# Silu of the gate product in place of tanh and two products, in a two-layer scan and expert kernel

**Trace summary.** One profiled execution on the slowest core, in us unless ns is written; L12 is line 12 of the kernel. 1 busy time (PEld: TensorE's weight loads), 2 busy tenths in 40 slices (PEclk: granted clock), 3 DMA queues, 4 the chain that ended last, 5 costly groups with the idle time before them and its releaser, 6 DMA issues.

```text
span 700.2 us, 6917 instructions
## 1 busy us (share of the span) xinstructions
PE 576.2 (82%) x1838; PEld 269.2 (38%) x1838; DVE 486.1 (69%) x612; ACT 343.1 (49%) x562; POOL 319.9 (46%) x317
## 2 busy tenths in 40 slices
PE   0009929989999949999999999889799808999997
PEld 0004404434444314454545454434344303444442
DVE  4997997999947393999999897011011037999983
ACT  5534635536522313554545463334244328888871
POOL 4773643745534742445454545224133077564200
PEclk9999959999999979999999999999899958999999
DMA  4752442342302455223635377588564075898565
GB/s 154 252 167 81 161 165 89 120 152 92 105 15 100 172 209 215 86 75 118 244 105 209 135 272 259 148 269 244 151 146 105 31 112 98 129 181 148 134 147 135
DMA packets 76837, 103.82 MB, mean 148 GB/s; under 512 B 45440, under 2 KB 45568, under 8 KB 73344
## 3 DMA queue, kind: packets, MB, share of 16 engines
q1 hardware_dynamic: 60624, 66.93, 31.1%
q0 software_dynamic: 9408, 24.12, 14.8%
q10 hardware_dynamic: 6768, 12.32, 5.2%
HBM read 72.43 MB, written 20.71 MB: 133 GB/s over the span
## 4 chain that ended last, share of the span: by engine, by line
PE 49%; issue 15%; DVE 13%; DMA 11%; POOL 8%; ACT 3%; SPq 1%; POOLq 0%; DVEq 0%; ACTq 0%
PE bank L954 19%; PE bank L984 9%; DMA wexp<-in_expert_w_dram 8%; PE bank L1017 7%; PE bank L1026 6%; PE bank L852 3%; PE bank L880 2%; DVE fwd L1057 2%; POOL both L509 2%; DVE fwd L1060 2%; POOL slot_rows L536 2%; POOL both L515 2%; DVE both L1076 2%; DVE region L1095 1%; DVE both L1066 1%
## 5 line engine op out<-in xcount | busy, mean ns | idle before, releaser
L954 PE MATMUL bank<-wexp,work 128*128 x368 | 169.3, 604 | 13.4 <-DMA wexp<-in_expert_w_dram 13.3
L498 POOL TENSOR_TENSOR src<-src,kT 128x512 f32<-128x512 f32 x32 | 41.8, 1305 | 156.2 <-ACT src L623 143.2
L1076 DVE RECIPROCAL both<-both 128x512 f32<-128x512 f32 x32 | 107.1, 3346 | 0.2
L954 PEld LDWEIGHTS bank<-wexp,work 128*128 128x128 f32 x368 | 69.2, 194 | 94.8 <-issue 94.8
L1102 DVE SCALAR_TENSOR_TENSOR work<-work,bank 128x512 f32<-128x512 f32 x39 | 26.7, 684 | 96.7 <-ACT work L641 96.5
L984 PE MATMUL bank<-wexp,work 128*128 x184 | 82.8, 593 | 1.4 <-ACT work L681 1.4
L880 PE MATMUL bank<-wexp,region 128*128 128x512 f32 x128 | 59.8, 613 | 11.2 <-DVE region L1119 9.4
L641 ACT ACTIVATE work<-bank 128x512 f32<-128x512 f32 x39 | 23.3, 596 | 89.0 <-PE bank L954 53.1
L891 PE MATMUL bank<-region,rw 128*32 128x512 f32 x32 | 6.5, 899 | 69.7 <-DVE region L1095 69.7
L1017 PE MATMUL bank<-region,wexp 128*128 128x512 bf16 x256 | 60.3, 389 | 4.2 <-DMA wexp<-wexp 2.6
L919 PE MATMUL bank<-region,wexp 128*128 128x512 f32 x128 | 63.4, 641 | 0.0
(11 more groups left out here) (144 smaller groups left out, 975.6 us busy)
## 6 DMA issues: line engine op xcount, KB each, us to landing
wexp<-in_expert_w_dram SPq DMA_DIRECT2D x24, 1024.0 KB, 8.3
slot_rows<-work SPq DMA_DIRECT2D x24, 256.0 KB, 3.5
work<-slot_rows ACTq DMA_DIRECT2D x23, 256.0 KB, 2.7
slot_out<-work ACTq DMA_DIRECT2D x23, 256.0 KB, 4.5
kT<-in_ft_dram SPq DMA_DIRECT2D x20, 256.0 KB, 2.6
tx<-in_xt_dram SPq DMA_DIRECT2D x16, 256.0 KB, 2.7
work<-in_w1t_dram SPq DMA_DIRECT2D x16, 256.0 KB, 2.8
work<-in_w2t_dram SPq DMA_DIRECT2D x16, 256.0 KB, 3.3
```

The costliest lines, as they stand in the source:

```text
L498: g.tensor_tensor(out=src[:, 1], in0=src[:, 0], in1=kT[:, p], op=ALU.mult).then_inc(s_pre, 1)
L954: last = mm(ps[:, :], xeT[:, s % 2, k, :], wexp[:, bass.ds(at + (m_ * KC + k) * F, F)], start=k == 0, stop=k == KC - 1)
L1076: v_.reciprocal(h_den, h_den).then_inc(s_rec, 1)
```

**Old kernel.**

| what | value |
|---|---|
| median time | 705.72 us (700.89 to 707.06) |
| profiled execution's own time | 701.95 us |
| its span | 700.2 us |
| mean granted TensorE clock | 0.956 of full speed |
| TensorE matmul busy | 576.2 us (82%) |
| VectorE busy | 486.1 us (69%), of it 155.1 of the 190 us from 60 to 250 us, 147.4 of the 170 us from 250 to 420 us |
| ScalarE busy | 343.1 us (49%), of it 86.1 and 79.3 us in the same stretches |
| GpSimd busy | 319.9 us (46%) |

**Computes.**

```python
logits = x @ router_w
expert_idx = jnp.argmax(logits, axis=-1)
score = jax.nn.sigmoid(jnp.max(logits, axis=-1))
xs = x * score[:, None]
for e in range(n_experts):
    m = (expert_idx == e)[:, None]
    xe = jnp.where(m, xs, 0.0)
    h = jax.nn.silu(xe @ gate_w[e]) * (xe @ up_w[e])
    out = out + jnp.where(m, h @ down_w[e], 0.0)
shared = jax.nn.silu(x @ shared_gate_w) * (x @ shared_up_w) @ shared_down_w
```

**Patch.** ScalarE applies Silu to the gate product and writes one of two buffers; VectorE multiplies it by the up product in one instruction. The product between the scans and the reciprocal (`gate_t`) is gone with its semaphore. The gate bank on TensorE comes free after Silu, no longer after VectorE's first product.

```diff
-        gtanh = work[:, 0, :]
-        gt1 = work[:, 1, :]
+        gsilu = [work[:, 0, :], work[:, 1, :]]
...
-            def gate_tanh(k):
+            def gate_silu(k):
                 act.wait_ge(s_g, k + 1)
-                if k:
-                    act.wait_ge(s_gt, k)
-                a_(gtanh, GPS[k % 2][:, :], ACT.Tanh, scale=0.5).then_inc(s_tanh, 1)
+                if k >= 2:
+                    act.wait_ge(s_h, k - 1)
+                a_(gsilu[k % 2], GPS[k % 2][:, :], ACT.Silu).then_inc(s_silu, 1)
...
                 if k >= 2:
-                    pe.wait_ge(s_gt, k - 1)
+                    pe.wait_ge(s_silu, k - 1)
...
-                pe.wait_ge(s_gt, NT + s - 1)
+                pe.wait_ge(s_silu, NT + s - 1)
...
-            def gate_t(k):
-                dve.wait_ge(s_tanh, k + 1)
-                if k:
-                    dve.wait_ge(s_h, k)
-                v_.scalar_tensor_tensor(out=gt1, in0=gtanh, scalar=1.0, in1=GPS[k % 2][:, :],
-                                        op0=ALU.add, op1=ALU.mult).then_inc(s_gt, 1)
-
             def hidden(k):
                 b, c, s = k // 4, k % 4, k - NT
-                dve.wait_ge(s_gt, k + 1)
+                dve.wait_ge(s_silu, k + 1)
                 dve.wait_ge(s_u, k + 1)
...
-                v_.scalar_tensor_tensor(out=dst, in0=gt1, scalar=0.5, in1=UPS[k % 2 if s < 0 else 0][:, :],
-                                        op0=ALU.mult, op1=ALU.mult).then_inc(s_h, 1)
+                v_.tensor_tensor(out=dst, in0=gsilu[k % 2], in1=UPS[k % 2 if s < 0 else 0][:, :],
+                                 op=ALU.mult).then_inc(s_h, 1)
...
                 if n is not None:
                     scans(n)
-                if s + 1 < NS:
-                    gate_t(NT + s + 1)
                 if n is not None:
                     invert(n)
                 if s + 1 < NS:
                     hidden(NT + s + 1)
```

More of the change, by code:

```diff
@@ L232, in build @@
         s_u = sem("s_u")
-        s_tanh = sem("s_tanh")
+        s_silu = sem("s_silu")
         s_h = sem("s_h")
-        s_gt = sem("s_gt")
         s_down = sem("s_down")
@@ L734, in _ @@
                 if 0 <= k < NT:
-                    gate_tanh(k)
+                    gate_silu(k)
                 if z == NCH + 3:
@@ L761, in _ @@
                     a_(wq[:, :, 1:2], wq[:, :, 0:1], ACT.Sqrt).then_inc(s_sq, 1)
-            gate_tanh(NT)
+            gate_silu(NT)
             for s in range(NS):
@@ L770, in _ @@
                 if s + 1 < NS:
-                    gate_tanh(NT + s + 1)
+                    gate_silu(NT + s + 1)
                 for j in ratios_of(s):
@@ L1152, in _ @@
                     scans(n)
-                if 0 <= k < NT:
-                    gate_t(k)
                 if n is not None:
@@ L1181, in _ @@
                     v_.tensor_scalar(w(6), w(5), 1.0 / 127.0, None, ALU.mult).then_inc(s_rms, 1)
-            gate_t(NT)
             hidden(NT)
```

**Effect.** The edit cost 1.7% of the run time.

The kernel after the change takes 717.23 us (median of four, 713.67 to 725.4) against 703.65 us before: ratio 1.0174, 95% interval 1.0098 to 1.025. The 703.65 us are the median of the three times given ahead of the prediction and a fourth. One of the four times here (725.4 us) and three in the experiments come from executions in a slower state at a lower granted clock; medians and ranges hold them, ratios leave them out. The profiled execution took 717.61 us, its span is 715.9 us (700.2 before).

A forecast was written before the change was run, and what follows sets the result against it. The prediction took TensorE to bound the kernel, with a loop through ScalarE, GpSimd and VectorE about as fast. It summed 705.7 + 2 (stage A) + 5 (stage B) = 712.7 us, said 712, range 701 to 723.

The forecast's parts named there:

- about 52 loads: Some 14 steps of stage A and 12 of stage B each have two table loads, together 67 us of ScalarE.
- way to the other side: Silu shares the table of Exp and Tanh, nothing is added, about 699 us; faster by over 1% had chance 0.17.
- about +2 us: Stage A: load ahead of Exp delays quotient 1.28 us, VectorE returns 0.68, at three or four places where TensorE waits.
- VectorE's wait for tanh ahead of the reciprocal: On VectorE, at the gates: the change removes this wait along with one product per gate; no size given.
- some 0.9 us a step, 10 us: Stage B, 12 steps: one load stays in the loop with almost no slack, the other hides before Exp.
- about 5 absorbed: Stage B: about 5 of 10 us absorbed by copies' lead over TensorE and its expert weight waits, leaving +5 us.
- The 12.5 us: Stage B: loop from one exponential to the next, 0.79 us of it idle, against a step of 11.65 us.

**Why the prediction was right, and which of its terms were off.**

**The main cause.** Silu and Exp don't share a ScalarE table, so 52 more table loads of 1283 ns appear (67 us of ScalarE). With Tanh set in place of Silu and everything else of the change kept, they are gone and the kernel takes 698.5 us, 0.5% less than before, instead of 1.7% more: the loads cost 2.2%, some 15.6 us. Silu put into the old kernel, with both VectorE products kept, gave +2.25%. The single VectorE product itself gains about 3 us.

**Loads and direction.** The prediction took it that Silu isn't in the table of Exp and counted about 52 loads; there are 52, and it forecast slower, 712 us in a range of 701 to 723. Measured 717.2. Mechanism and direction were right; of the loss it had about 7 us, and by the ratio it is 12.2 us. The prediction's way to the other side, a shared table with about 699 us, names the time that the kernel without loads has, 698.5 us, partly by luck: it counted 7 us for the single product from an old kernel at 705.7 us, and the product gained about 3 us against an old kernel that took 703.2 us beside it.

The Trainium skill, page "ScalarE: Activation LUTs", section "Table sets: the hidden batching unit", says that tables are loaded as named sets and advises to batch calls by set, not by function; the 53 loads in alternating places agree. The same page, section "What ACT_TABLE_LOAD costs", gives 1283 ns for the load and about 1380 ns more for a drain. The 1283 ns agree. The second part doesn't: Silu ended at 168.37 us, the load ran from 168.38 to 169.66 and the exponential began at 169.68, so a switch costs about 1.3 us here, and the measurement decides.

**Stage A (the first layer's scan with the shared network): the term "about +2 us" had the wrong sign.** Measured -1.2 us at the shared network's last down products. That is the difference of two larger terms: 5.1 us lost to loads (265.0 us against 259.9 with Tanh in that stage) and 6.3 us gained by the single product (266.25 against 259.9). The prediction had the mechanism, a load hidden in ScalarE's idle time ahead of the gate and one in the open ahead of Exp, and 1.28 us at three or four places is near the 5.1 us. It gave the VectorE product too little: 0.68 us at those same places. VectorE's wait for tanh ahead of the reciprocal, which it named as removed, got no term of its own; in the old kernel that wait came five times in this stage, 14.1 us in all. How the 6.3 us are shared between that wait and the product itself, no run separated.

**Expert tiles with a scan chunk: "some 0.9 us a step, 10 us" was near, the "about 5 absorbed" failed.** Tiles 1 to 12 took 141.7 us against 129.75, +11.9 us (tiles are counted from 0). Of these 8.3 us are the loads' (133.4 us with Tanh in Silu's place); the other 3.6 us stand between the two kernels without loads and are no cost of Silu. The loop goes from one transfer of the scan input through GpSimd, ScalarE's exponentials and the copy that makes the scan source back to the next transfer, and it turned in 12.64 us against TensorE's 11.6 us step. The 12.5 us that the prediction read for a turn of the old kernel was a long one, with 1.57 us of waiting for the transfer; the turns beside it took 11.73 and 10.65 us. The loop ran ahead of TensorE in the old kernel, and the prediction took that lead for a store to be drawn on. It was drawn on, but it had also kept the transfer clear of others: in the old kernel the input of tile 8's turn left 2.5 us ahead of three expert weight loads and was there after 2.98 us. Behind the change it left 0.1 us behind them and took 7.37 us, TensorE waited 4.57 us for the copy of the hidden tile, and its next product ran at a granted clock of 0.50 (1.2 GHz, 5.85 us for 3.60). Nor did the waits for expert weights absorb more than 1.2 us in sum: 12.1 us after, 13.3 before.

That the loads hurt there through the loop is shown by moving one copy: with the scan source made ahead of Silu and every load kept, the kernel took 703.7 us, ratio 1.002, tiles 1 to 12 took 129.55 us, and the step was 11.61 us again. Part of that, 0.35% to 0.7%, the move also gains where there are no loads; there the step was 11.61 us with the copy in either place.

**What the prediction hadn't: the first two expert tiles, +4.3 us.** There TensorE waits for ScalarE's copy of a transposed quotient, which stands behind Silu's load in ScalarE's order: 2.16 and 2.32 us against 0.92 in each. The product behind the second wait took 4.67 us for 3.60, with the granted clock at 0.50 for a stretch. With Tanh in the shared network and Silu in the expert tiles alone the loss was there too, 4.4 us.

**What stays open.** Tiles 12 to 22 vary by up to 7 us between kernels (116.6 us with the copy moved in the old kernel, 123.1 us behind the change), with the waits for expert weights; no run separated that. The loads' 2.2% are good to about 0.8 points either way, and the split over the stages comes from one trace of each kernel. The 3.6 us by which the single product without loads was slower in tiles 1 to 12 went with longer waits for expert weights (3.43 us for 1.39), and what made these longer wasn't tested.

**What to carry to other kernels.**

Before putting one ScalarE function in place of another, count the changes of table along ScalarE's program order, not the functions: here one swap between exponentials made 52 loads. A load costs where it stands in a loop that turns about as fast as the engine that sets the pace, and nothing where the engine idles anyway; so look for the loop through other engines and transfers, and move what closes it ahead of the load. An engine's lead over the pace is not free to spend, as it is what hides the next late transfer.

**What the runs showed of the hardware.**

- A load is placed ahead of the wait of the function that needs it: in stage A it began at 166.17 us, ended at 167.45, and Silu, released by TensorE, began at 167.77. So the load ahead of a function that waits is hidden as far as the wait is long.
- Silu in turns with Exp made 52 loads of 1283 ns (67 us of ScalarE); Tanh in turns with Exp, in the same kernel, made none of them.
- Removing one product of 0.68 us at each of stage A's 16 gates (10.9 us of VectorE's work) brought the stage's end forward by 6.3 us, in one trace of each kernel.
- TensorE's granted clock was 1.00 ahead of a wait of 4.57 us, 0.74 on average over the stretch with the wait and 0.50 behind it, and the wait cost 2.25 us more than its length (the next product took 5.85 us for 3.60). Waits of 0.76 us left it at 1.00.
- A 256 KB transfer issued 0.1 us behind three of 1 MB took 7.4 us to its use, against 3.55 us two turns earlier; in the old kernel one issued 9.1 us behind such loads took 4.5 us.
